# Second feed-forward bank first, the output's transposition later, and cross values folded by chunk on 32x32 tiles

### What is the reference?

```python
def layer0(z, g):
    q, k, v = heads(z @ Wq + bq), heads(z @ Wk_is + bk_is), heads(z @ Wv_is + bv_is)   # 16 heads of 16
    is_ctx = merge(softmax(q @ k.T * scale + causal) @ v) @ Wo_is + bo_is
    g_tokens = (g @ Wg + bg).reshape(B, 4, D)
    k_cs, v_cs = heads(g_tokens @ Wk_cs + bk_cs), heads(g_tokens @ Wv_cs + bv_cs)
    cs_ctx = merge(softmax(q @ k_cs.T * scale) @ v_cs) @ Wo_cs + bo_cs
    gate = sigmoid(concat([is_ctx, cs_ctx]) @ Wgate + bgate)
    x = ln(z + gate * cs_ctx + (1 - gate) * is_ctx, ln1)
    x = ln(x + gelu(x @ W1 + b1) @ W2 + b2, ln2)
    return x @ Wout + bout
x = x + layer0(x, cond); x = x + rnn(x, cond); x = x + lstm(x, cond); x = x + ssm(x, cond)
```

### What was edited?

The fold goes by chunk: the values of a chunk's 8 batches times 4 tokens (32 rows of output) by heads, on 16 tiles of 32 x 32 (row group = head in a group of four, column group = group and parity), into four banks with 512 columns each. GpSimd makes the odd and even halves of a chunk's values ahead of it. The first fold runs in the first slot, fold c+1 in the second slot of chunk c, its store follows, and a chunk's load waits for that store. In every slot the feed-forward's second bank (hidden 512 to 1023) is filled and passed through gelu ahead of the first, the second layer waits for all of gelu, and the transposition of x2 stands behind the fold and the first tile of the slot.

```diff
+        vcsT = carve(KT, B, NK)
+        vcs_odd = carve(2, KT, CB * NK)
-        vw_stage = carve(2, 4, 2 * D)
+        vw_stage = carve(4, 2 * D)
...
+            def store_vw(c):
                 for e in range(2):
+                    sp.wait_ge(vw_done[e], 2 * (c + 1))
+                dst = vw_dram.rearrange("(g r o) (c q) n -> c g o q r n", c=NCH, r=4, o=2)[c]
+                for g in range(KT):
+                    for odd in range(2):
+                        tile = 32 * (2 * g + odd)
+                        sp.dma_start(dst[g, odd], vw_stage[tile:tile + 32]).then_inc(st_vw, 16)
...
+            def fold_values(c):
+                pe.wait_ge(vodd_done, 2 * (c + 1))
+                if not since(c, 1):
                     pe.wait_ge(kcs_done, 2)
                     pe.wait_ge(row_done, 2)
+                else:
+                    pe.wait_ge(abias_done, PAIRS * c - 3)
+                    pe.wait_ge(gelu_done, count(FT * PAIRS * (c - 1)))
+                apart(pe)
                 for r in range(4):
                     rows = slice(32 * r, 32 * r + 32)
-                    x = mm(psum[:, 4 + r, :], vcsT[rows, odd, g, m, :], w_cs[rows, g, :], start=True, stop=True)
+                    for g in range(KT):
+                        for odd in range(2):
+                            tile = 32 * (2 * g + odd)
+                            x = mm(psum[tile:tile + 32, 4 + r, :], vcs_odd[rows, odd, g, :], w_cs[rows, g, :],
+                                   start=True, stop=True)
                 x.then_inc(vw_ps, 1)
...
             def ff_up(q, i):
-                pe.wait_ge(y_done, u)
...
-                for half in range(2):
+                for half in (1, 0):
+                    if half == 0:
+                        pe.wait_ge(y_done, u)
...
             def ff_down(q, i):
+                pe.wait_ge(gelu_done, FT * (u + 1))
                 for k in range(FT):
-                    if k % 4 == 0:
-                        pe.wait_ge(gelu_done, FT * u + k + 4)
...
             def slot(c, p):                      # TensorE
-                    for u in range(4):
-                        fold_values(u)
+                    fold_values(0)
...
-                if first_slot(c, p, 1):
-                    fold_values(4)
-                    fold_values(5)
                 if fed:
                     ff_up(*fed)
-                if closed:
-                    turn_x2(*closed)
+                if p == 1 and before(c, NCH - 1):
+                    fold_values(c + 1)
                 if opens(c):
                     if p == 0:
                         value_tile(c, 0)
...
+                if closed:
+                    turn_x2(*closed)
+                if opens(c):
                     transposes(c, p)
                 if closed:
                     out_proj(*closed)
                 if opens(c):
-                    if first_slot(c, p, 1):
-                        fold_values(6)
-                        fold_values(7)
...
             def gelu(q, i):
-                for f in range(FT):
+                for f in (4, 5, 6, 7, 0, 1, 2, 3):
...
+            def fold_copy(c):                    # ScalarE; VectorE has the same for banks 4 and 5
+                act.wait_ge(vw_ps, c + 1)
+                act.wait_ge(st_vw, 64 * c)
                 for r in range(2, 4):
+                    ac(vw_stage[:, r, :], psum[:, 4 + r, :], ACT.Copy).then_inc(vw_done[1], 1)
...
                 if projected:
                     gate(*projected)
+                if p == 1 and before(c, NCH - 1):
+                    fold_copy(c + 1)
...
+            def split_values(c):                 # GpSimd, in the first slot of a chunk for the next
+                pool.wait_ge(vw_ps, c)
+                for odd in range(2):
+                    tt(vcs_odd[:, odd], vcsT[:, :, bass.ds(c * CB, CB), :].rearrange("p g b j -> p g (b j)"),
+                       par[:, odd:odd + 1].unsqueeze(2).broadcast_to([P, KT, CB * NK]), ALU.mult
+                       ).then_inc(vodd_done, 1)
```

More of the change, by code:

```diff
@@ L107, in cond_resid_kernel @@
         gtT = carve(NK, KT, B)
-        vcsT = carve(2, KT, 2, P)
+        vcsT = carve(KT, B, NK)
+        vcs_odd = carve(2, KT, CB * NK)
         mask_f, bgc = carve(T), carve(8)
@@ L125, in cond_resid_kernel @@
         mask_r = ctx.enter_context(nc.sbuf_tensor("mask_r", [P, T], BF16))
-        vw_dram = nc.dram_tensor("vw_dram", (H * NK, B, 2 * D), F32, kind="Internal").ap()
+        vw_dram = nc.dram_tensor("vw_dram", (H, B * NK, 2 * D), F32, kind="Internal").ap()
         taps_dram = nc.dram_tensor("taps_dram", (D, P), F32, kind="Internal").ap()
@@ L158, in cond_resid_kernel @@
         ld_kbd = sem("ld_kbd")
-        st_vw = [sem(f"st_vw_{m}") for m in range(2)]
+        st_vw = sem("st_vw")
+        vodd_done = sem("vodd_done")
         vw_ps = sem("vw_ps")
@@ L954, in load_xr @@
                 load(ld_xr, xres, a["xT"].rearrange(kp, p=P)[:, :, bass.ds(c * CN, CN)])
-            def store_vw(u):
-                m, g, odd = u // 4, u // 2 % 2, u % 2
+            def store_vw(c):
                 for e in range(2):
[L959 to L962, removed]
+                    sp.wait_ge(vw_done[e], 2 * (c + 1))
[4 more added lines that the diff above has]
+                        sp.dma_start(dst[g, odd], vw_stage[tile:tile + 32]).then_inc(st_vw, 16)
             def load_vw(c, i):
+                sp.wait_ge(st_vw, 64 * (c + 1))
+                apart(sp)
                 sp.wait_ge(a_ps, count(PAIRS * c - (2 if i == 0 else 0)))
                 apart(sp)
-                src = vw_dram.rearrange("q (i s) n -> s q i n", s=2)[:, :, bass.ds(c * PAIRS + 2 * i, 2), :]
+                src = vw_dram.rearrange("h (c i s j) n -> c s i h j n", i=PAIRS, s=2, j=NK)[c]
                 for half in range(2):
-                    sp.dma_start(vw[64 * half:64 * half + 64, 2 * i:2 * i + 2], src[half]).then_inc(ld_vw[i], 16)
+                    for pair in range(2 * i, 2 * i + 2):
+                        sp.dma_start(vw[64 * half:64 * half + 64, pair], src[half, pair]).then_inc(ld_vw[i], 16)
             def spread_k(c):
@@ L990, in _ @@
                 load(ld_w, dst, dram)
-            for u in range(4):
-                store_vw(u)
-            for r in range(2):
-                sp.wait_ge(st_vw[r], 128)
+            store_vw(0)
             for i in range(2):
@@ L999, in _ @@
             load_xr(0)
[L1000 to L1003, removed]
+            store_vw(1)
             load_vw(1, 0)
@@ L1011, in chunk @@
                     load_zt(c + 1)
+                    store_vw(c + 1)
                     load_vw(c + 1, 0)
@@ L1114, in value_tile @@
                 else:
-                    pe.wait_ge(vw_done[0], 8)
+                    pe.wait_ge(vw_done[0], 2)
                 for b in range(2):
@@ L1185, in project @@
                 if i % 2 == 0:
-                    pe.wait_ge(ld_vw[i // 2], 32 * (q + 1))
+                    pe.wait_ge(ld_vw[i // 2], 64 * (q + 1))
                 pe.wait_ge(abias_done, u)
@@ L1190, in project @@
                     pe.wait_ge(v1_done, 4 * (q + 1))
-                if i == 1 and isinstance(q, int) and q == 0:
-                    pe.wait_ge(vw_done[0], 16)
+                if i == 1 and before(q, NCH - 1):
+                    pe.wait_ge(vw_done[0], 2 * (q + 2))
                 if i == 2 and before(q, NCH - 1):
@@ L1225, in ff_up @@
                 pe.wait_ge(x1t_done, KT * (u + 1))
-                pe.wait_ge(y_done, u)
                 if isinstance(u, int) and u == 0:
                     pe.wait_ge(ld_w, LD_W)
-                    pe.wait_ge(vw_done[1], 16)
-                for half in range(2):
+                if i == 0 and before(q, NCH - 1):
+                    pe.wait_ge(vw_done[1], 2 * (q + 2))
+                for half in (1, 0):
+                    if half == 0:
+                        pe.wait_ge(y_done, u)
                     for j in range(4):
@@ L1239, in ff_down @@
                 u = PAIRS * q + i
+                if i == 3 and before(q, NCH - 2):
+                    pe.wait_ge(vw_done[1], 2 * (q + 3))
+                pe.wait_ge(gelu_done, FT * (u + 1))
                 for k in range(FT):
-                    if k % 4 == 0:
-                        pe.wait_ge(gelu_done, FT * u + k + 4)
                     x = mm(psum[:, 6, 0:D], hT[:, k, :], w2[:, k, :], start=k == 0, stop=k == FT - 1)
@@ L1336, in setup @@
                        col("bk_cs", g), None, ALU.add).then_inc(kcs_done, 1)
-                dve.wait_ge(par_done, 2)
                 dve.wait_ge(vcs_ps, 1)
[L1339 to L1343, removed]
+                dve.tensor_copy(vcsT.rearrange("p g b j -> p g j b"),
+                                psum[:, 4, :].rearrange("p (g j b) -> p g j b", g=KT, j=NK)).then_inc(vcs_done, 1)
             def gate_weights():
@@ L1360, in bias_rows @@
                    ).then_inc(row_done, 1)
[L1362 to L1365, removed]
+            def fold_copy(c):
```

(37 more changed lines are left out.)

### What does the profiler show before the change?

How to read it: one execution, slowest core, us unless ns; L and a number is a source line. 1 busy time by engine, 2 the same in 40 slices (tenths; PEclk the granted TensorE clock), 3 DMA queues, 4 the chain that set the end, 5 groups by cost and what they waited for, 6 DMA issues and landing times. The chain is left out here.

```text
span 1092.7 us, 25657 instructions
## 1 busy us (share of the span) xinstructions
PE 994.4 (91%) x9326; PEld 731.2 (67%) x9326; DVE 584.8 (54%) x1476; ACT 494.6 (45%) x1293; POOL 187.3 (17%) x343
## 2 busy tenths in 40 slices
PE   6669999999999999999999986899999999998688
PEld 4446776776777777777767775567676766764445
DVE  2545666675675756666756752244444444443364
ACT  0234545454554645464544541444444444442354
POOL 1001222122122222222221221111111111110000
PEclk9778999999999999999999998999999999998789
DMA  8664112101101111121111022900000000000013
GB/s 271 175 177 106 31 39 59 58 22 40 58 19 38 58 41 36 38 58 47 30 38 39 4 85 68 161 14 14 14 14 12 14 14 13 13 14 11 2 39 116
DMA packets 71983, 57.48 MB, mean 53 GB/s; under 512 B 40704, under 2 KB 56576, under 8 KB 71936
## 3 DMA queue, kind: packets, MB, share of 16 engines
q1 hardware_dynamic: 71936, 56.84, 20.5%
HBM read 35.71 MB, written 12.71 MB: 44 GB/s over the span
## 5 line engine op out<-in xcount | busy, mean ns | idle before, releaser
L472 PE MATMUL psum<-arena 128*64 128x384 f32 x1024 | 199.0, 485 | 3.9 <-DVE arena L651 3.3
L1234 PEld LDWEIGHTS psum<-arena 128*128 128x128 f32 x1024 | 116.9, 192 | 17.0 <-issue 13.3
L1234 PE MATMUL psum<-arena 128*128 128x128 f32 x1024 | 121.9, 277 | 5.7 <-DVE arena L1447 4.3
L1243 PE MATMUL psum<-arena 128*128 128x256 f32 x512 | 118.9, 385 | 0.0
L478 PEld LDWEIGHTS psum<-arena 128*64 128x64 f32 x1024 | 69.5, 134 | 68.6 <-issue 68.6
L1243 PEld LDWEIGHTS psum<-arena 128*128 128x128 f32 x512 | 94.6, 190 | 14.3
L1584 ACT ACTIVATE arena<-psum,arena 128x128 f32<-128x128 f32 x64 | 25.8, 453 | 163.6 <-PE psum L1207 163.6
L1389 DVE TENSOR_REDUCE arena<-psum 128x16 f32<-128x1024 f32 x32 | 39.2, 1224 | 111.6 <-PE psum L1150 111.6
L791 ACT ACTIVATE arena<-psum 128x256 f32<-128x256 f32 x64 | 24.6, 384 | 144.6 <-PE psum L472 144.6
L1680 POOL TENSOR_TENSOR arena<-arena 128x1 f32<-128x1 f32 x64 | 35.1, 548 | 317.1 <-DVE arena L1458 317.1
L478 PE MATMUL psum<-arena 128*64 128x128 f32 x1024 | 88.8, 271 | 0.0
(11 more groups left out here) (168 smaller groups left out, 1957.8 us busy)
## 6 DMA issues: line engine op xcount, KB each, us to landing
arena<-in_xT SPq DMA_DIRECT2D x16, 512.0 KB, 3.6
vw_dram<-arena SPq DMA_DIRECT2D x32, 256.0 KB, 3.9
arena<-vw_dram SPq DMA_DIRECT2D x32, 256.0 KB, 3.9
arena<-arena SPq DMA_DIRECT2D x64, 64.0 KB, 2.4
arena<-in_x_nat SPq DMA_DIRECT2D x8, 512.0 KB, 3.6
arena<-taps_dram SPq DMA_DIRECT2D x2, 2048.0 KB, 18.6
arena<-arena SPq DMA_DIRECT2D x128, 32.0 KB, 2.9
out<-arena SPq DMA_DIRECT2D x16, 256.0 KB, 2.3
```

Source lines behind the costliest of these rows:

```text
L472: x = mm(psum[64 * h:64 * h + 64, 2 + r, 0:3 * P], src[:, k, :], w[:, k, 0:3, h * P:(h + 1) * P], start=False, stop=w is wh2 and k == 1, s ...
L1234: x = mm(psum[:, 6 + half, j * P:(j + 1) * P], w1[:, k, f * P:(f + 1) * P], x1T[:, k, :], start=k == 0, stop=k == 1)
L1243: x = mm(psum[:, 6, 0:D], hT[:, k, :], w2[:, k, :], start=k == 0, stop=k == FT - 1)
```

### What were the times without the change?

| | before |
|---|---|
| median of 3 runs | 1093.22 us |
| profiled execution | 1094.54 us, span 1092.7 us |
| PE busy | 994.4 us (91%) |
| DVE busy | 584.8 us (54%) |
| ACT busy | 494.6 us (45%) |
| POOL busy | 187.3 us (17%) |
| granted TensorE clock, 30 to 60 us | 0.77 |
| granted TensorE clock, 60 to 90 us | 0.66 |
| granted TensorE clock, 90 to 120 us | 1.00 |

### What was predicted before the run?

TensorE was taken to bound the kernel, with waits for VectorE's chain to the bias sum. 1093.2 plus 30 in the slots less 19 at the start gave 1104, some 2 back from the clock: 1102 us expected, range 1089 to 1112.

### Faster or slower?

Slower: a run takes 1.3% more time than it did.

The kernel takes 1108.3 us (median of 4 runs, 1104.68 to 1111.75) against 1093.31 before: 1.0127 times the time, interval 1.0102 to 1.0152, 15 us slower. The profiled execution took 1104.68 us, its span is 1102.9 us.

What follows compares the result with a forecast made beforehand.

Steps and rivals of the forecast that it cites:

- the sign: Whole kernel: slower than before, given a chance of 0.70.
- about 30 us lost in the slots: Slots of all chunks: six chunks at 3.4 us and seven at 1.4 cost about 30 us.
- the moved transposition leaves TensorE idle: Every slot: TensorE idles until the bias sum; 0.3 us lost in third and fourth slots, 0.8 in the first.
- filling the feed-forward's second bank first buys nothing: Feed-forward in the slots: the 0.18 us wait that the swapped banks remove buys nothing.
- a second slot with a fold costs 3.4 us: Second slots: fold, transposition and ScalarE's copies make pv start near 385.5 instead of 382.12, 3.4 us.
- the way to a faster kernel: Start keeps full clock, 5 us more; fold's copies hide, second slot costs 2 us: 1089 us; faster 0.21.
- the start gains 19 us: Start: value tiles wait for one fold, not four, 11 us; three folds fewer in the second slot, 8 us.
- the clock perhaps 2 more: Granted clock, low in most of 30 to 90 us, may return sooner and give back some 2 us.

### Why was the prediction right about the sign, and what it sized wrongly?

The forecast was 1102 us, slower by 9: about 30 us lost in the slots, 19 won at the start, and some 2 given back by the clock. The kernel took 1108.3, slower by 15.

**The cause.** The kernel is slower because the output's transposition was moved behind work that waits for the bias sum. With that one move undone, and the rest of the change kept, the kernel took 1082.5 us instead of 1108.3. With the new order alone, and the old folds, it took 1109.1 against 1092.9 before. The fold by chunk is a gain: with the slots' old order it gave 1082.3 us.

**That the moved transposition leaves TensorE idle: right, and underrated.** The prediction said that VectorE's chain from the scores to the bias sum is not shortened, so that TensorE idles until it ends and has the transposition still to do. The end of a second slot's scores and the operand of the transposition, from the timelines of the kernel before and of the kernel after:

```profile
371.61 0.42 PE L1150 MATMUL psum<-arena 128*64 128x32 f32 x8
379.03 0.41 DVE L1462 TENSOR_SCALAR arena<-arena 128x256 f32<-128x256 f32 x1
```

```profile
368.56 0.42 PE L1154 MATMUL psum<-arena 128*64 128x32 f32 x8
375.98 0.41 DVE L1460 TENSOR_SCALAR arena<-arena 128x256 f32<-128x256 f32 x1
```

The bias sum ends at 380.31 us before and at 377.26 after, both 8.3 us behind the end of the scores. The transposition needs an operand that is ready about 0.9 us sooner. In the old order TensorE waited 0.51 us for that operand, transposed, and waited for the rest; in the new one it waits 1.98 us in one piece. First slots grew by 0.56 us (0.8 was forecast), third and fourth by 0.4 (0.3).

**That filling the feed-forward's second bank first buys nothing: right, where it was tested.** The feed-forward ends about 0.4 us earlier, and all of it is waited off at the next operand from VectorE. With and without the swap of the banks, the transposition early in both, the kernel took 1082.48 and 1082.33 us. With the transposition late the swap was not taken out by itself; there, by an estimate from the 0.4 us, it lengthens the one long wait by as much, and so it may have a part in the drops of the clock told below.

**That a second slot with a fold costs 3.4 us, 20 of the 30 us lost: the size nearly right, the weight on the fold wrong.** Second slots grew by 3.0 us. With the transposition early the same fold cost 2.0 us, which the forecast held for the way to a faster kernel. The other 1.0 is the order's. The fold starts 10.1 us into the slot either way, and ScalarE copies x2 ahead of the fold; with the transposition late, x2 is there only behind the fold, ScalarE is late with the copies that follow, and pv (the softmax times the values) waited 1.02 us for ScalarE instead of 0.37 for VectorE. The fold itself took 1.15 us, against about 1.3 forecast: 32 instructions on sixteen tiles in the time that 8 on four tiles took before (1.14). The Trainium skill says under "PSUM Bottleneck", in Performance Considerations of TensorEngine Tiling (Array Packing), that tiling speeds up TensorE and not the copies out of PSUM. The trace agrees: the copies of a fold took 1.29 us on VectorE and 1.08 on ScalarE, as they did before the change, and pv waits for what stands behind them on ScalarE.

**That the start gains 19 us, and the clock perhaps 2 more: right to about what runs differ by.** The third slot's scores came 22.4 us sooner, and in other runs with the new fold this moment differs by up to 3 us. The value tiles waited for one fold instead of four and started at 40.01 us, where 39.9 was forecast. The granted clock between 30 and 60 us was 0.94 instead of 0.77, and between 60 and 90 us 0.94 instead of 0.66.

**The step that failed: the clock was priced in the start alone.** The longer wait was taken for lost time only, so the slots have no term for a lower clock. In the run, some of these waits were followed by a fall of the granted clock: after a wait of 2.00 us a stretch of 3.6 us had 0.54, which is nearly all of it at the lower level, 1.2 GHz, and a query tile took 3.54 us instead of 1.98. Five slots of the profiled run were 1.5 to 1.7 us longer for it. With eight extra matmuls in the wait the clock stayed at 1.00 in such a stretch, the long slots were gone, and the kernel took 1100.4 us instead of 1108.3: 7.9 us. The Trainium skill describes in TensorE: Matmul & The Clock Gate, "What's actually happening", a gate with two states that idle time closes. The trace shows both levels, and the run with the wait filled shows that it is the idle time. The sign does not hang on the drops: with the wait filled the kernel was still slower than before, 1100.4 us against 1092.9.

The account of the profiled run, from the slots' lengths: start -22.4 us; six second slots +18.8 (one of them with part of a drop); first slots +4.0; third and fourth +12.8, of which the drops are about 8; the last two slots -0.8; the layers behind -2.2. That makes +10.2, the difference of the spans. That it lies so near the forecast of +9 is partly luck: the drops, which the forecast left out, are nearly made up by second slots that lost 18.8 us where 20.4 was forecast, a start that gained 22.4 where 21 was, and 3 us less in the last slots and the layers behind, which it did not price. The medians differ by 15.0. The profiled execution is the fastest of four; the three slower ones had a mean granted clock of 0.967 to 0.969 against its 0.974, which would fit more drops of the same kind, but no trace shows where they lost their time.

### What carries over to other kernels?

Where an engine works in program order and waits twice in a row, put the work whose operand comes first between the two waits: moving that work behind the later wait joins the two into one long idle time and shortens nothing. Before reordering TensorE, find the chain on the other engines that ends its wait; if the change does not shorten that chain, time saved ahead of it is only waited off. A longer idle time on TensorE is also to be priced at the lower clock afterwards, and a change that bundles two parts can hide a gain behind a loss, here 10.6 us behind 26.

### What was unexpected of the hardware?

Waits of about 2 us, in slots in which TensorE was otherwise busy, were enough for the granted clock to fall, but not each time. In the profiled run of the kernel after there were 14 waits of 1.9 to 2.0 us in the slots, and six of them were followed by slow matmuls; after the twelve waits of about 1.8 us there were none. With the new order alone six of the seven waits of 2.0 us were followed by a slow query tile. In the two runs with the transposition early, TensorE's waits from the second chunk to the last slot's scores were at most 1.15 us, and one slot was longer by about 1.1 us, at a clock of 0.50. Why one wait of 2.0 us is followed by a drop and the next is not, no run here shows. And filling the wait with work that no one uses was worth 7.9 us.

The fold's 32 instructions on 32x32 tiles (16 matmuls of 512 columns) took 1.15 us, the 8 on 32x128 tiles (4 matmuls of 512 columns) 1.14 us: the twelve further tiles cost nothing that the trace shows.
